# Key and value projections of one turn as 64-row products beside each other, and the maxima between their halves

## The chip, the cores and the metric

One Trainium2 chip, all 8 cores, one launch. Every core runs the same program on its own 256 query rows; no core waits for another. The metric is the time on the device in microseconds, that of the slowest core.

## The reference, cut to what matters

Input `x` is 2048 tokens of 128 features in float32. The kernel computes attention with 16 heads of 64, plus a mixture of experts on the layer-normalised input, plus the residual:

```
xn = layernorm(x)
q, k, v = split(xn @ w_qkv.T)                      # 16 heads of 64
q = q * cos + rotate_half(q) * sin + fenc          # fenc = fourier @ w_fproj.T + b_fproj
k = k * cos + rotate_half(k) * sin + fenc
attn = softmax(q @ k.T / 8);  out = (attn @ v) @ w_out.T + b_out
y = x + out + moe(xn)
```

Keys and values of all 2048 tokens are computed on every core; queries only for its own 256.

## The kernel before

**Numbers in two parts.** Products that need more than one pass are made of a high part and a low part (`xh`, `xl`; `wh`, `wl`; `kh`, `kl`; `qh`, `ql`): three matmuls, high x high, high x low, low x high. So a chunk of keys (128 features of a pair of heads x 512 tokens) is three matmuls of 512 columns with all 128 rows, and a block of values (128 tokens x 256 columns, four heads) is three of 256 columns.

**Turns.** The heads are taken in 8 pairs `p`. A turn `t` handles 256 tokens of keys for one pair, so a pair has 8 turns (8p to 8p+7) and there are 64. In turn t stand:

- `S`: the scores of the turn, 32 matmuls of 64 rows (one head) x 128 x 256 columns. The two heads of a pair sit on rows 0 to 63 and 64 to 127. The scores wait for the exponential of the turn before (`exp_done`), for ScalarE reads `scores_at` in the same banks.
- `O`: attention x values, for two turns together, in every even turn.
- `mx`: maxima. For the next pair of heads, scores of 128 queries x 512 tokens are made roughly once (one matmul per head, 64 rows, 512 columns), and VectorE takes the maximum over each bank (`mparts`). Eight such pairs of matmuls belong to a pair of heads. From them VectorE makes `mwide`, TensorE turns it (`mq`), and ScalarE copies it out, before the first scores of the pair.
- `kk`: keys of one chunk into one of two key banks, in odd turns. VectorE multiplies it with tables (`k_sin`, then the bank itself), and adds `fenc`; a DMA swaps rows of `k_sin` into `k_turn`.
- `kf`, one odd turn later: VectorE adds `k_turn` to the key bank, then ScalarE rounds the bank to `kh`. `kl`, another turn on: VectorE subtracts `kh` from the bank. Only then is the bank free for the keys after the next (`wait_low`).
- `v`: two blocks of values, in odd turns. `qp`: queries of a later pair of heads, six matmuls, once in eight turns. `pj`, `den`: output projection and denominators, once in eight turns.

**Order.** Nothing is scheduled at run time. `make_plan` writes one list, `EVENTS`, and each engine walks it in that order and does what of each event is its own. An engine is in order, so a wait of one event holds all behind it. The lists of places that set the order are the constants with `_AT`: for example maxima of chunk c stand at `MAX_AT`, keys at `KEYS_AT`, the `kf` addition at `WAVES_AT`, `kl` at `LEFT_AT`. In a plain odd turn (33, say) the order is `S(33)`, two `mx`, `kf`, `kk`, `v`; in the even turn behind it `S(34)`, two `mx`, `O(32)`, `O(33)`, then `kl`. The even turn's maxima are the first that read the chunk of `kh` which the odd turn's `kf` completes. In the last turn of a pair (31) it is two `mx`, `S(31)`, `kl`, `v`, `mq`, `kf`, `kk`.

**Banks.** Besides two banks for scores, one for `O` and two for keys there is a ring of three banks for everything else (`mx`, `v`, `qp`, `mq`, ...). Event n of the ring takes bank n modulo 3 and waits until what stood in it is read (`wait_read`, counters `emptied` by reader).

**TensorE** issues all its matmuls through one helper, line 451, so the rows below are told apart by their tiles.

Of the kernel before, what the change touches and what calls it, by code (L numbers as in the profile page):

```python
# [8 lines left out]
ALU = mybir.AluOpType  # L9
# [42 lines left out]
READER = {"xt": "act", "rk": "dve", "hd": "dve", "qp": "dve", "fe": "act", "mx": "dve", "mq": "turn",  # L52
          "v": "act", "ct": "dve", "ex": "dve", "den": "dve", "pj": "dve"}
RING_SLOTS = 3
# [54 lines left out]
MAX_TURNED_AT = -1  # L109
FIRST_VALUES_AT = (0, 0, 0, 1, 1, 3, 3, 5)  # L110

# [6 lines left out]
def make_plan():  # L118
# [59 lines left out]
    for t in sorted({*rows, *cols, *full}):  # L178
        assert t >= 0


        maxima = [ev for ev in rows.get(t, []) if ev[0] == "mx"]
        early = maxima[:2] if len(maxima) > 2 else []
        rows.get(t, []).sort(key=lambda ev: ev[0] != "pj" and ev not in early)
        if t % TURNS == TURNS - 1 and t < ALL:

            order = ("mx", "S")
            rows[t].sort(key=lambda ev: order.index(ev[0]))
            full[t].sort(key=lambda ev: ev[0] != "v")
            at_v = sum(ev[0] == "v" for ev in full[t])  # L190
            if t < ALL - 1:
                full[t].insert(at_v, ("mq", t // TURNS + 1))
        if t < TURNS:

            full.get(t, []).sort(key=lambda ev: ev[0] not in ("fe", "v", "qs", "qh"))
        plan[t] = rows.get(t, []) + cols.get(t, []) + full.get(t, [])
    return plan


# [19 lines left out]
FILL = {ev: n for n, ev in enumerate(FILLS)}  # L219
RING = [ev for ev in EVENTS if in_ring(ev)]  # L220
PLACE = {ev: n for n, ev in enumerate(RING)}

# [12 lines left out]
def block_kernel(nc, x_in, w_in, wv_in, wf_in, wo_in, bo_in, wg_in, wd_in, cos_in, sin_in, swapped_in, four_in,  # L235
                 ident_in, tri_in, earlier_in, out):
    with ExitStack() as ctx:
# [77 lines left out]

        filled = sem("ring_filled")
        emptied = {"low": sem("ring_read_low"), "dve": sem("ring_read_dve"), "act": sem("ring_read_act"), "turn": sem("ring_read_turn")}
# [12 lines left out]
        def slot(ev):  # L330
            return scores_at[:, ev[1] % 2, :] if ev[0] == "xt" else ring[PLACE[ev] % RING_SLOTS]

# [116 lines left out]
        def _(pe):  # L449
# [40 lines left out]
            def values(t):  # L490
# [12 lines left out]
                last.then_inc(values_done, 1)  # L503

            def waves(to, at):
                return mm(to, wf[0:FROWS, :], four[0:FROWS, at], start=False, stop=False)
# [9 lines left out]
            def fill(ev):  # L516
                kind, to = ev[0], slot(ev)
                if in_ring(ev):
                    i = PLACE[ev]
                    if (kind == "mx" and ev[4] == 0 or kind == "pj" and ev[2] == 0) and i + 1 >= RING_SLOTS:  # L520
                        wait_read(pe, RING[i + 1 - RING_SLOTS])
                    if i >= RING_SLOTS:
                        wait_read(pe, RING[i - RING_SLOTS])
                if ev == ("xt", 0):
# [99 lines left out]
            for ev in EVENTS:  # L624
# [7 lines left out]
                elif kind == "dn":  # L632
                    wait_read(pe, RING[PLACE[("den", PAIRS - 1)] - RING_SLOTS])
                    folded_sums(PAIRS - 1, slot(("den", PAIRS - 1)), False)
                elif kind in READER:
                    fill(ev)
# [32 lines left out]
        def _(act):  # L669
# [11 lines left out]
            def handle(ev):  # L681
# [64 lines left out]
                elif kind == "qh":  # L746
                    p = ev[1]
                    act.wait_ge(q_summed, p + 1)
                    if p >= QSETS:
                        act.wait_ge(scores_done, TURNS * (p - QSETS + 1))  # L750
                    act.copy(qh[p % QSETS][:, :], q_sum[:, :]).then_inc(q_high_done, 1)
                elif kind == "mq":
                    p = ev[1]
# [36 lines left out]
        def _(dve):  # L790
# [74 lines left out]
            def handle(ev):  # L865
# [59 lines left out]
                elif kind == "kl":  # L925
# [3 lines left out]
                    dve.wait_ge(k_high_done, n + 1)  # L929
                    dve.tensor_tensor(kl[p % 2][:, at], k_banks[n % 2][:, :], kh[p % 2][:, at].bitcast(F32), ALU.subtract).then_inc(k_rest_done, 1)  # L930
                elif kind == "qp":
                    p = ev[1]
# [192 lines left out]
```

## Time and profile before

| | |
|---|---|
| time, median of 3 runs | 278.48 us (276.68 to 279.75) |
| the profiled execution, its own time | 278.31 us |
| its span, from first to last instruction | 276.5 us on core 0, the slowest |
| the other cores | 271.8 to 274.1 us |
| busy: TensorE, VectorE, ScalarE, GpSimd | 93%, 78%, 50%, 63% |
| DMA queues, share of 16 engines | 24% |

The span is one execution on the slowest core. The profiled execution's own time holds 1.8 us more than its span. The granted clock of TensorE averages 0.988 to 1.000 over the cores.

### The profile page before, as it was taken

What the parts mean: (1) busy time and instruction counts of PE and PEld (TensorE: products, weight loads), DVE (VectorE), ACT (ScalarE), POOL (GpSimd) and SP (SyncE); (2) the same over time, 40 slices, a digit from 0 to 9 for tenths busy, and PEclk for the clock granted to TensorE, in tenths of its full rate; (3) what the DMA queues carried; (4) which work ended last, traced back from release to release, by engine and by line L of the source; (5) the groups of instructions that cost most, each with busy time, mean ns of one, the idle gap of its engine ahead of it and who ended that gap; (6) DMA issues with size and microseconds to landing.
All of it is one profiled execution on the core that took longest, in us unless ns stands there. A gap on an engine that the chain in (4) does not pass through costs nothing.

```text
span 276.5 us, 6258 instructions; the slowest of 8 cores (271.8 to 276.5 us)
## 1 busy us (share of the span) xinstructions
PE 257.0 (93%) x2369; PEld 190.2 (69%) x2369; DVE 214.7 (78%) x425; ACT 138.2 (50%) x252; POOL 175.2 (63%) x118
## 2 busy tenths in 40 slices
PE   7299888899899999999999999999999999899994
PEld 7275546677578767876787678777776776577463
DVE  0778586798887898789878987898779878569472
ACT  2257557454446455545554555455556454555121
POOL 0204503468859985998599859985898677633810
PEclk9779999999999999999999999999999999999999
DMA  5996003511221121113111221122111115000000
GB/s 128 281 276 223 7 1 80 155 29 34 68 58 33 31 76 43 36 29 72 44 36 34 70 50 28 40 66 49 30 40 38 42 42 172 20 0 2 0 4 19
DMA packets 10573, 17.20 MB, mean 62 GB/s; under 512 B 2502, under 2 KB 4264, under 8 KB 10288
## 3 DMA queue, kind: packets, MB, share of 16 engines
q1 hardware_dynamic: 10544, 16.81, 23.6%
q8 instruction: 19, 0.31, 0.5%
q14 instruction: 10, 0.08, 0.1%
HBM read 9.33 MB, written 0.13 MB: 34 GB/s over the span
## 4 chain that ended last, share of the span: by engine, by line
PE 72%; DVE 15%; issue 5%; DMA 4%; ACT 2%; SPq 1%; DVEq 0%; ACTq 0%
PE ring L451 21%; PE scores_at L451 21%; PE oT L451 20%; PE k_bank L451 9%; DVE mparts L944 5%; DMA probs<-in_x 2%; DMA k_turn<-k_sin 2%; DVE k_bank L924 1%; DVE kl L930 1%; SPq L427 1%; DVE cos L837 1%; DVE probs L821 1%; DVE k_sin L911 1%; ACT v L764 1%; DVE k_bank L912 0%
## 5 line engine op out<-in xcount | busy, mean ns | idle before, releaser
L367 POOL TENSOR_TENSOR sums<-sums,probs 128x1024 f32<-128x1024 f32 x45 | 107.2, 2383 | 26.3 <-ACT probs L678 23.8
L944 DVE TENSOR_REDUCE mparts<-ring 128x1 f32<-128x512 f32 x128 | 82.2, 684 | 25.0 <-PE ring L451 24.4
L678 ACT ACTIVATE probs<-scores_at 128x1024 f32<-128x1024 f32 x64 | 66.1, 1033 | 57.4 <-PE scores_at L451 57.4
L451 PE MATMUL oT<-probs,v 128*64 128x256 f32 x512 | 62.5, 385 | 0.0
L451 PEld LDWEIGHTS oT<-probs,v 128*64 128x64 f32 x512 | 33.8, 136 | 21.0 <-issue 6.6
L451 PE MATMUL scores_at<-qh,kh 64*128 64x256 f32 x256 | 41.9, 322 | 0.8 <-ACT mq L756 0.5
L451 PE MATMUL scores_at<-qh,kl 64*128 64x256 f32 x256 | 36.4, 279 | 0.0
L451 PE MATMUL scores_at<-ql,kh 64*128 64x256 f32 x256 | 36.3, 278 | 0.0
L451 PE MATMUL scores_at<-mq,share 64*128 64x256 f32 x256 | 36.1, 277 | 0.0
L451 PEld LDWEIGHTS scores_at<-qh,kh 64*128 64x128 f32 x256 | 24.3, 184 | 14.6 <-issue 12.0
L738 ACT CAST kh<-k_bank 128x512 fp32r<-128x512 f32 x32 | 18.9, 591 | 28.1 <-DVE k_bank L924 23.5
L451 PE MATMUL ring<-kh,qh 64*128 64x512 f32 x128 | 28.7, 442 | 3.9 <-ACT logits L765 1.7
L367 POOL TENSOR_TENSOR sums<-probs 128x1024 f32<-128x1024 f32 x7 | 16.7, 2390 | 17.0 <-ACT probs L678 17.0
L451 PEld LDWEIGHTS scores_at<-ql,kh 64*128 64x128 f32 x256 | 24.4, 186 | 0.3
L451 PEld LDWEIGHTS scores_at<-mq,share 64*128 64x128 f32 x256 | 24.5, 186 | 0.0
L451 PEld LDWEIGHTS scores_at<-qh,kl 64*128 64x128 f32 x256 | 24.4, 186 | 0.0
L912 DVE TENSOR_TENSOR k_bank<-k_bank,cos 128x512 f32<-128x512 f32 x32 | 22.1, 690 | 1.6 <-PE k_bank L451 1.5
L924 DVE TENSOR_TENSOR k_bank<-k_bank,k_turn 128x512 f32<-128x512 f32 x28 | 19.4, 693 | 3.7 <-DMA k_turn<-k_sin 3.7
L911 DVE TENSOR_TENSOR k_sin<-k_bank,swapped 128x512 f32<-128x512 f32 x28 | 19.2, 684 | 3.3 <-PE k_bank L451 3.3
L917 DVE TENSOR_TENSOR k_bank<-k_bank,fenc 128x512 f32<-128x512 f32 x28 | 19.6, 700 | 1.2
L451 PEld LDWEIGHTS ring<-kh,qh 64*128 64x128 f32 x128 | 12.3, 184 | 11.7 <-DVE mparts L944 6.8
L451 PE MATMUL ring<-wvh,xh 128*128 128x256 f32 (+1 forms) x64 | 19.2, 299 | 1.0 <-DVE mparts L944 0.9
(131 smaller groups left out, 427.7 us busy)
## 6 DMA issues: line engine op xcount, KB each, us to landing
k_turn<-k_sin SPq DMA_DIRECT2D x112, 64.0 KB, 2.1
w_raw<-in_w SPq DMA_DIRECT2D x6, 192.0 KB, 2.7
probs<-in_x SPq DMA_DIRECT2D x4, 256.0 KB, 6.6
cos<-in_cos SPq DMA_DIRECT2D x4, 256.0 KB, 10.7
sin<-in_sin SPq DMA_DIRECT2D x4, 256.0 KB, 11.5
swapped<-in_swapped SPq DMA_DIRECT2D x1, 1024.0 KB, 14.8
swapped<-in_wd SPq DMA_DIRECT2D x1, 1024.0 KB, 5.0
probs<-in_four SPq DMA_DIRECT2D x4, 196.0 KB
```

The source lines that it names most:

```text
L367: eng.tensor_tensor(to, to if n > 1 else old, new, ALU.add).then_inc(summed, 1)
L427: sp.dma_start(k_turns[n % 2][to:to + DH // 2, :], k_sins[n % 2][DH * h + 1 - half:DH * (h + 1):2, :])\
L451: return pe.matmul(o, l, r, start=start, stop=stop, skip_group_check=True)
L678: act.activation(probs[:, t % SLOTS, :, :, :].rearrange("p a b c -> p (a b c)"), scores_at[:, :, :].rearrange("p a b -> p (a b)"), ACT.Exp ...
L738: act.copy(kh[p % 2][:, CHUNK * c:CHUNK * (c + 1)], k_banks[n % 2][:, :]).then_inc(k_high_done, 1)
L764: act.copy(v[g % 2][:, s, :], to[:, 0:GROUP * P])
L821: ins = dve.tensor_scalar(x[:, b, :], x[:, b, :], mean_var[:, b, 0:1], stats[:, 2, b:b + 1], ALU.subtract, ALU.mult)
L911: dve.tensor_tensor(k_sins[n % 2][:, :], k, swapped[:, at], ALU.mult).then_inc(k_sined, 1)
L912: dve.tensor_tensor(k, k, cos[:, at], ALU.mult).then_inc(k_roped, 1)
L917: dve.tensor_tensor(k, k, fenc[:, at], ALU.add).then_inc(k_fenced, 1)
L924: dve.tensor_tensor(k, k, k_turns[n % 2][:, :], ALU.add).then_inc(k_summed, 1)
L944: dve.tensor_reduce(mparts[:, OWN_BLOCKS * h + i_q, c:c + 1], to[:, :], AX.X, ALU.max).then_inc(emptied["dve"], 1)
```

## The change

In the odd turns 3 to 39 that have keys of one chunk and one event of values (19 turns), the 128-row products are cut into halves of 64 rows. Keys of the upper rows and values of the lower rows are issued alternately (`ka`, first halves); later keys of the lower rows and values of the upper rows (the events `kk` and `v`, second halves), accumulating in the same banks. The order in such a turn becomes: scores, first halves, the turn's two maxima, second halves. In the turn with queries, first halves of the queries (`qa`) come ahead of the scores and the second ones behind them; the two kinds of query product now have a bank each (`qp`, `qr`), which VectorE reads with one operation each, as before. In the last turn of a pair of heads both maxima stay ahead of the scores; first halves follow the scores, then the turned maxima, also as 64-row products into two banks (`mr`, `mq`), which ScalarE copies out one by one, then the second halves. Second halves wait on a counter `half_done` that the first halves raise. Values of turns 3 and 5 in the first pair are moved to turns 5 and 7, so that one event stands in each.

A ring event no longer takes bank n modulo 3, but the bank whose present content comes first in `EVENTS`; keys' and values' banks are taken at the first halves.

Resulting orders: turn 33 is `S`, `ka`, two `mx`, `kf`, `kk`, `v`; turn 29 is `qa`, `S`, `qr`, `qp`, `ka`, two `mx`, `kf`, `qs`, `kk`, `v`; turn 31 is two `mx`, `S`, `kl`, `ka`, `mr`, `mq`, `kf`, `ql`, `kk`, `v`. Even turns are unchanged.

```diff
@@ -107,7 +107,8 @@
 MAX_TURNED_AT = -1
-FIRST_VALUES_AT = (0, 0, 0, 1, 1, 3, 3, 5)
+FIRST_VALUES_AT = (0, 0, 0, 1, 1, 3, 5, 7)
+JOINT_FROM, JOINT_GROUPS = 3, (0, 1, 2)
@@ -194,7 +195,35 @@
         plan[t] = rows.get(t, []) + cols.get(t, []) + full.get(t, [])
+        if t >= JOINT_FROM and t % 2 and joint_values(full.get(t, [])):
+            plan[t] = side_by_side(t, rows[t], cols.get(t, []), full[t], early)
     return plan
+def joint_values(full):
+    found = [ev for ev in full if ev[0] == "v" and ev[1] in JOINT_GROUPS]
+    return found[0] if len(found) == 1 and any(ev[0] == "kk" for ev in full) else None
+def side_by_side(t, rows, cols, full, early):
+    values = joint_values(full)
+    keys = next(ev for ev in full if ev[0] == "kk")
+    turned = [ev for ev in full if ev[0] == "mq"]
+    queries = [ev for ev in full if ev[0] == "qp"]
+    rest = [ev for ev in full if ev[0] not in ("v", "kk", "mq", "qp")]
+    maxima = [ev for ev in rows if ev[0] == "mx" and ev not in early]
+    row = [ev for ev in rows if ev not in maxima]
+    for ev in queries:
+        at = row.index(("S", t))
+        row[at:at + 1] = [("qa", ev[1]), ("S", t), ("qr", ev[1]), ev]
+    start = ("ka", *keys[1:], *values[1:])
+    if turned:
+        row = maxima + row + cols + [start, ("mr", turned[0][1]), turned[0]]
+    else:
+        row = row + [start] + maxima + cols
+    return row + rest + [keys, values]
@@ -217,8 +246,37 @@
 FILL = {ev: n for n, ev in enumerate(FILLS)}
-RING = [ev for ev in EVENTS if in_ring(ev)]
-PLACE = {ev: n for n, ev in enumerate(RING)}
+JOINT = {ev[1:3]: ("v", *ev[3:5]) for ev in EVENTS if ev[0] == "ka"}
+HALVES = [ev for ev in EVENTS if ev[0] in ("ka", "qa")]
+HALVED = {ev[1] for ev in EVENTS if ev[0] == "qa"}
+TURNED_BY_HALVES = {ev[1] for ev in EVENTS if ev[0] == "mr"}
+def ring_order():
+    out = []
+    for ev in EVENTS:
+        if ev[0] == "ka":
+            out.append(JOINT[ev[1:3]])
+        elif ev[0] == "qa":
+            out += [("qp", ev[1]), ("qr", ev[1])]
+        elif in_ring(ev) and ev not in out:
+            out.append(ev)
+    return out
+def ring_places():
+    place, prior = {}, {}
+    held = [None] * RING_SLOTS
+    for ev in ring_order():
+        at = min(range(RING_SLOTS), key=lambda i: (-1 if held[i] is None else EVENTS.index(held[i]), i))
+        place[ev], prior[ev] = at, held[at]
+        held[at] = ev
+    return place, prior
+PLACE, PRIOR = ring_places()
@@ -502,6 +560,49 @@
+            def wait_place(ev):
+                if PRIOR[ev] is not None:
+                    wait_read(pe, PRIOR[ev])
+            def keys_and_values(p, c, first):
+                _, g, s = JOINT[p, c]
+                k, to = k_banks[(CHUNKS * p + c) % 2], slot(JOINT[p, c])
+                w_k, w_v = slice(P * K, P * (K + 1)), slice(GROUP * P * g, GROUP * P * (g + 1))
+                of_keys, of_values = ROWS if first else ROWS[::-1]
+                high, low = wh[p % 2], wl[p % 2]
+                for j in range(V_BLOCKS[g]):
+                    to_k, to_v = (t[:, OWN * j:OWN * (j + 1)] for t in (k, to))
+                    at = slice(CHUNK * c + OWN * j, CHUNK * c + OWN * (j + 1))
+                    b = slice(P * (V_BLOCKS[g] * s + j), P * (V_BLOCKS[g] * s + j + 1))
+                    for n, (w, x_k, x_v, u) in enumerate(((high, xh, xh, wvh), (high, xl, xh, wvl), (low, xh, xl, wvh))):
+                        start, stop = first and n == 0 and j == 0, not first and n == 2
+                        if first:
+                            mm(to_k, w[of_keys, w_k], x_k[of_keys, at], start, stop)
+                        last_v = mm(to_v, x_v[of_values, b], u[of_values, w_v], start, stop)
+                        if first:
+                            last = last_v
+                        else:
+                            last_k = mm(to_k, w[of_keys, w_k], x_k[of_keys, at], start, stop)
+                if first:
+                    last.then_inc(half_done, 1)
+                else:
+                    last_v.then_inc(filled, 1)
+                    last_k.then_inc(k_filled, 1)
+            def query_halves(p, first):
+                to, to_turned = slot(("qp", p)), slot(("qr", p))
+                upper, lower = ((to, Q), (to_turned, RQ)) if first else ((to_turned, RQ), (to, Q))
+                high, low = wh[p % 2], wl[p % 2]
+                for n, (w, part) in enumerate(((high, xh), (high, xl), (low, xh))):
+                    for row, (o, f) in zip(ROWS, (upper, lower)):
+                        last = mm(o[:, 0:OWN], w[row, P * f:P * (f + 1)], part[row, 0:OWN], first and n == 0, not first and n == 2)
+                        if not first and n == 2:
+                            last.then_inc(filled, 1)
+                if first:
+                    last.then_inc(half_done, 1)
             def waves(to, at):
@@ -516,11 +617,9 @@
                 if in_ring(ev):
-                    i = PLACE[ev]
-                    if (kind == "mx" and ev[4] == 0 or kind == "pj" and ev[2] == 0) and i + 1 >= RING_SLOTS:
-                        wait_read(pe, RING[i + 1 - RING_SLOTS])
-                    if i >= RING_SLOTS:
-                        wait_read(pe, RING[i - RING_SLOTS])
+                    if (kind == "mx" and ev[4] == 0 or kind == "pj" and ev[2] == 0):
+                        wait_place((*ev[:-1], 1))
+                    wait_place(ev)
                 if ev == ("xt", 0):
@@ -630,8 +729,47 @@
                 elif kind == "dn":
-                    wait_read(pe, RING[PLACE[("den", PAIRS - 1)] - RING_SLOTS])
+                    wait_place(("den", PAIRS - 1))
                     folded_sums(PAIRS - 1, slot(("den", PAIRS - 1)), False)
+                elif kind == "ka":
+                    _, p, c, g, s = ev
+                    n = CHUNKS * p + c
+                    wait_place(("v", g, s))
+                    if c == 0:
+                        pe.wait_ge(wl_done, p + 1)
+                    wait_low(pe, n - 2)
+                    if g == 0:
+                        pe.wait_ge(wvl_done, 1)
+                        wait_read(pe, ("xt", s // 2))
+                    keys_and_values(p, c, True)
+                elif kind == "kk" and ev[1:] in JOINT:
+                    pe.wait_ge(half_done, 1 + HALVES.index(("ka", *ev[1:], *JOINT[ev[1:]][1:])))
+                    keys_and_values(ev[1], ev[2], False)
+                elif kind == "v" and ev in JOINT.values():
+                    continue
+                elif kind == "qa":
+                    wait_place(("qp", ev[1]))
+                    wait_place(("qr", ev[1]))
+                    pe.wait_ge(wl_done, ev[1] + 1)
+                    query_halves(ev[1], True)
+                elif kind == "qr":
+                    pe.wait_ge(half_done, 1 + HALVES.index(("qa", ev[1])))
+                    query_halves(ev[1], False)
+                elif kind == "qp" and ev[1] in HALVED:
+                    continue
+                elif kind == "mr":
+                    p = ev[1]
+                    wait_place(ev)
+                    wait_place(("mq", p))
+                    pe.wait_ge(mwide_ready, p + 1)
+                    for i_q in range(OWN_BLOCKS):
+                        at = slice(DH * i_q, DH * (i_q + 1))
+                        for row, to in zip(ROWS, (slot(ev), slot(("mq", p)))):
+                            last = mm(to[:, at], mwide[row, i_q, :, :].rearrange("p h r -> p (h r)"), minus[row, row])
+                            if i_q == OWN_BLOCKS - 1:
+                                last.then_inc(filled, 1)
+                elif kind == "mq" and ev[1] in TURNED_BY_HALVES:
+                    continue
                 elif kind in READER:
@@ -749,6 +887,12 @@
                     act.copy(qh[p % QSETS][:, :], q_sum[:, :]).then_inc(q_high_done, 1)
+                elif kind == "mr" or kind == "mq" and ev[1] in TURNED_BY_HALVES:
+                    p, h = ev[1], kind == "mq"
+                    if p >= 2:
+                        act.wait_ge(scores_done, TURNS * (p - 1))
+                    of_half = mq[p % 2][:, :].rearrange("p (i q) -> p i q", i=OWN_BLOCKS)[:, :, DH * h:DH * (h + 1)]
+                    act.copy(of_half, to[:, 0:P].rearrange("p (i q) -> p i q", i=OWN_BLOCKS)).then_inc(emptied["turn"], 1)
                 elif kind == "mq":
@@ -928,6 +1072,11 @@
                     dve.tensor_tensor(kl[p % 2][:, at], k_banks[n % 2][:, :], kh[p % 2][:, at].bitcast(F32), ALU.subtract).then_inc(k_rest_done, 1)
+                elif kind == "qr":
+                    dve.wait_ge(q_low_done, ev[1])
+                    dve.tensor_tensor(q_turn[:, :], to[:, 0:OWN], sin[:, 0:OWN], ALU.mult).then_inc(emptied["dve"], 1)
+                elif kind == "qp" and ev[1] in HALVED:
+                    dve.tensor_tensor(q_sum[:, :], to[:, 0:OWN], cos[:, 0:OWN], ALU.mult).then_inc(emptied["dve"], 1)
                 elif kind == "qp":
```

## Rows read from the trace of the kernel before

**Rows 1.** The page, part 1: busy time, share of the span, instructions, by engine.

```profile
PE 257.0 (93%) x2369; PEld 190.2 (69%) x2369; DVE 214.7 (78%) x425; ACT 138.2 (50%) x252; POOL 175.2 (63%) x118
```

**Rows 2.** Stretch of eight turns: busy of PE, PEld, DVE, ACT, POOL, clock; its waits.

```profile
129.30:157.10 27.80, 27.61 (x277) 20.90 (x276) 23.95 (x41) 14.78 (x25) 22.38 (x15) 1.00 0.20 47
...
PEld k_bank L451 <- DVE kl L930: 0.2, 1, 0.2
```

**Rows 3.** Timeline, TensorE, turns 32 to 35: start us, duration us, engine, line, operation, tiles.

```profile
158.52 1.95 PE L451 MATMUL oT<-probs,v 128*64 128x256 f32 x16
...
160.40 0.39 PE L451 MATMUL scores_at<-qh,kh 64*128 64x256 f32 x2
...
161.44 0.40 PE L451 MATMUL ring<-kh,qh 64*128 64x512 f32 x2
...
163.36 0.39 PE L451 MATMUL scores_at<-qh,kh 64*128 64x256 f32 x2
...
163.59 0.28 PE L451 MATMUL scores_at<-ql,kh 64*128 64x256 f32 x2
...
163.70 0.28 PE L451 MATMUL scores_at<-qh,kl 64*128 64x256 f32 x2
...
164.54 0.49 PE L451 MATMUL ring<-kh,qh 64*128 64x512 f32 x2
...
164.96 1.95 PE L451 MATMUL oT<-probs,v 128*64 128x256 f32 x16
...
167.72 0.37 PE L451 MATMUL scores_at<-qh,kh 64*128 64x256 f32 x2
```

**Rows 4.** Timeline, VectorE and ScalarE, turn 33.

```profile
161.88 1.29 DVE L944 TENSOR_REDUCE mparts<-ring 128x1 f32<-128x512 f32 x2 [0.81 <-PE ring L451]
...
163.08 0.69 DVE L924 TENSOR_TENSOR k_bank<-k_bank,k_turn 128x512 f32<-128x512 f32 x1
...
163.80 0.59 ACT L738 CAST kh<-k_bank 128x512 fp32r<-128x512 f32 x1 [1.13 <-DVE k_bank L924]
```

**Rows 5.** Timeline, TensorE, VectorE, ScalarE, turn 29, which has queries.

```profile
146.36 0.39 PE L451 MATMUL scores_at<-qh,kh 64*128 64x256 f32 x2
...
147.42 0.39 PE L451 MATMUL ring<-kh,qh 64*128 64x512 f32 x2
...
149.86 0.41 DVE L938 TENSOR_TENSOR q_turn<-ring,sin 128x256 f32<-128x256 f32 x1
149.99 0.59 ACT L738 CAST kh<-k_bank 128x512 fp32r<-128x512 f32 x1 [1.33 <-DVE k_bank L924]
...
150.19 0.41 DVE L939 TENSOR_TENSOR q_sum<-ring,cos 128x256 f32<-128x256 f32 x1
```

**Rows 6.** Timeline, the three engines, turn 31, last of a pair of heads.

```profile
153.30 0.50 PE L451 MATMUL ring<-kh,qh 64*128 64x512 f32 x2
...
155.51 0.68 DVE L930 TENSOR_TENSOR kl<-k_bank,kh 128x512 fp32r<-128x512 f32 x1
...
155.74 0.41 PE L451 MATMUL ring<-minus,mwide 128*128 128x128 f32 x2
...
156.18 0.37 ACT L756 CAST mq<-ring 128x256 fp32r<-128x256 f32 x1 [0.36 <-PE ring L451]
...
156.25 0.50 PE L451 MATMUL k_bank<-xh,wh 128*128 128x512 f32 x1
...
157.14 0.39 PE L451 MATMUL scores_at<-qh,kh 64*128 64x256 f32 x2
```

**Rows 7.** Timeline, TensorE, turns 3 and 4: scores, maxima, next maxima.

```profile
55.69 0.28 PE L451 MATMUL scores_at<-qh,kh 64*128 64x256 f32 x2
...
56.65 0.49 PE L451 MATMUL ring<-kh,qh 64*128 64x512 f32 x2
...
60.58 0.39 PE L451 MATMUL ring<-kh,qh 64*128 64x512 f32 x2
```

More of the change, by code:

```diff
@@ L52 @@
 READER = {"xt": "act", "rk": "dve", "hd": "dve", "qp": "dve", "fe": "act", "mx": "dve", "mq": "turn",
-          "v": "act", "ct": "dve", "ex": "dve", "den": "dve", "pj": "dve"}
+          "mr": "turn", "qr": "dve", "v": "act", "ct": "dve", "ex": "dve", "den": "dve", "pj": "dve"}
 RING_SLOTS = 3
@@ L314, in block_kernel @@
         wh_done, wl_done, wvh_done, wvl_done = sem("wh_done"), sem("wl_done"), sem("wvh_done"), sem("wvl_done")
-        filled = sem("ring_filled")
+        filled, half_done = sem("ring_filled"), sem("half_done")
         emptied = {"low": sem("ring_read_low"), "dve": sem("ring_read_dve"), "act": sem("ring_read_act"), "turn": sem("ring_read_turn")}
@@ L330, in slot @@
         def slot(ev):
-            return scores_at[:, ev[1] % 2, :] if ev[0] == "xt" else ring[PLACE[ev] % RING_SLOTS]
+            return scores_at[:, ev[1] % 2, :] if ev[0] == "xt" else ring[PLACE[ev]]
         def wait_low(eng, n):
```

## The prediction

> **What bounds the kernel now.** I read the page first: TensorE is busy 93% of the span, VectorE 78% [rows 1]. A busy share doesn't say what a moved step costs, so I went on to the stretches of eight turns, of which four in a row are alike (turns 8 to 15 up to 32 to 39): one takes 27.8 us, TensorE works in 27.6 of it and its granted clock is 1.00, the level of 2.4 GHz [rows 2]. The list of waits of such a stretch names only fractions of a microsecond for TensorE, one of them keys waiting 0.2 us for VectorE's `kl` [rows 2]. From there on I read TensorE's timeline beside those of VectorE and ScalarE. The reader should watch one loop in them. It starts at the maxima (`mx`) of an odd turn:
>
> - TensorE starts the pair at 161.44; VectorE reads it from 161.88 (0.44 later), two reductions in 1.20, and only then starts the `kf` addition into the key bank at 163.08, since its queue is in order; ScalarE casts that to `kh` from 163.80 for 0.59; the maxima of the next even turn, which are the first to read this chunk of `kh`, start at 164.54 [rows 3, 4]. So a chain of 164.54 - 161.44 = 3.10 us leads from odd maxima to even maxima.
> - TensorE's own way between the two is keys, values and the scores: scores begin at 163.36, 1.92 after the odd maxima, and take 1.05, so it is there at 2.97 [rows 3]. The chain ends 0.13 later. TensorE looks full, but in this half of the loop VectorE and ScalarE already decide, by a hair.
>
> In the last turn of a pair of heads there is a second such place: TensorE waits for `mwide`, and the keys wait for `kl`, which ends at 155.51 + 0.68 = 156.19; the keys start at 156.25 [rows 6].
>
> **The change part by part.** Turns are named by S(t), the start of their scores. Nineteen odd turns, 3 to 39, are changed. All sums are against the profiled execution: span 276.5, its own time 278.31, so 1.8 lies around the span; the median of the runs shown is 278.48, 0.17 more.
>
> *Half products.* Keys and values of a turn were 3 matmuls of 512 columns and 6 of 256, 3072 columns. They become 24 of 64 rows and 256 columns, in 12 pairs on the two halves of the rows. The nearest row is the scores, also pairs of 64 rows and 256 columns, of which one starts every 0.118 us (163.59 to 163.70 in the rows, and 0.94 for eight) [rows 3]. Thus 6 pairs, the first halves, take 0.71, the second halves 0.71, and the sum is what the full ones took. Bounds: not below 0.71, as the columns are the same; above, 1.42, if the pairs didn't overlap. I take 0.71, since the scores have the very shape.
>
> *Changes of shape removed.* The first scores pair behind a product of 128 rows is 0.23 from the second instead of 0.12 [rows 3], so that entry costs 0.11. In a plain odd turn S(33) to S(34) is 2.96. With everything in 64 rows it would be 1.05 + 0.24 (maxima of 512 columns at the scores' rate) + 12 x 0.118 = 2.71, and the next scores save 0.10 more. That is 0.35 per turn, 6.7 us over 19 turns, if TensorE's own work were the path. The Trainium skill, TensorEngine Tiling (Array Packing), section Key Properties, says that going from one tiling mode to another drains TensorE. The trace agrees that a change costs time, and by that rule alone this change is a gain; that is my first rival.
>
> *Moved maxima, plain turns.* In the code of the change the order of an odd turn is scores, first halves, maxima, second halves. The maxima that opened the chain of 3.10 now come 0.71 later, and what covered the chain is shorter: from maxima to the next even maxima TensorE now has 0.24 + 0.71 + 0.94 = 1.89 of work, so it stands 1.2 us in front of those even maxima, and everything queued behind on its in-order engine (32 values products, then the next odd scores) stands with it. VectorE is idle before odd maxima anyway (0.81 us [rows 4]) and can't use the time: the `kf` addition stands behind the reductions in its queue. Sum from S(33) to S(35): scores with entry 1.05, first halves 0.71, so maxima at 1.76; chain 3.10, at 4.86; from even maxima to S(35) as before 167.72 - 164.54 = 3.18, so 8.04. Before it was 167.72 - 160.40 = 7.32. That is **+0.72**. The next pair of turns (35, 36) has the same form. Two per stretch: +1.44. The saved changes of shape bring nothing here, for they lie inside TensorE's wait.
>
> *Turn with queries (29, 37 and so on).* First query halves come ahead of the scores, the second after them, then first halves of keys and values, then maxima, whose two banks are those of the queries. From S(29) as it was: entry 0.11, query pairs 3 x 0.118 = 0.35, scores 0.94, 0.35 again, so the queries are whole at 1.75 and, with the last matmul's 0.28 less its spacing, read from about 1.96; first halves end at 2.46. VectorE's two query operations are 0.33 apart and the last takes 0.41 [rows 5], so the banks are free at 2.70 and the maxima start at about 2.80. Bounds 2.46 to 2.9. The chain here is 149.99 + 0.59 - 147.42 = 3.16 and 0.15 to TensorE (as from ScalarE's end at 164.39 to 164.54), 3.31, for one more small reduction lies in it. Even maxima at 6.11. Then a start behind a wait, 0.42 (164.54 to 164.96), and the values, 1.88 (158.52 to 160.40) [rows 3]: the next maxima at 8.41, where they stood at 153.30 - 146.36 = 6.94 [rows 5, 6]. **+1.47.**
>
> *Last turn of a pair of heads (31, 39 and so on).* Let its maxima start at 0 (153.30). Before: turned maxima (`mq`) at 2.44, keys at 2.95, next scores at 3.84 [rows 6]. The first halves now stand ahead of the turned maxima, and they write the key bank that `kl` of this turn still reads. VectorE reaches `kl` only behind reductions and `mwide`: end at 2.89, so the first halves start at 2.95, and TensorE, free since 0.34 + 0.94, stands 1.6. Turned maxima at 3.66. ScalarE starts 0.44 after them [rows 6] and now has two copies, of at most 0.37 each, taken as 0.57 together (an estimate between one copy and two in line, 0.37 to 0.74): end at 4.67, scores at 4.82. TensorE's own way (3.66 + 0.24 + 0.71 = 4.61) is hidden by that. **+0.98**, bounds 0.8 to 1.2.
>
> *Scores of the first turn of a pair of heads* lose their entry: -0.10. Its `kl`, on which the first halves of turn 33 wait, ends about 4.1 after S(32) by the same order of work, with the halves due at 3.16 + 1.05 = 4.21: hidden, but with 0.1 only.
>
> *The rest at nothing.* Query products are split as the others. The extra wait on `half_done` is one on TensorE itself, behind a maxima pair of 0.24, and costs at most 0.1 where the 1.2 wait hides it. ScalarE's `v` copies and the weight casts move with `kh` and stay ahead of the next exponential that TensorE needs. DMAs are the same and are issued no earlier than the key operations before them. The choice of the bank read first gives the old order wherever no halves stand.
>
> *Sum.* A stretch: 1.44 + 1.47 + 0.98 - 0.10 = 3.79. Four stretches (S(8) to S(40)): 15.2. In turns 3 and 4 the maxima already stand 60.58 - 56.65 = 3.93 apart and those of turn 3 start 1.0 after its scores [rows 7]; with the new order 1.76 + 3.10 = 4.86 against 4.89, nothing. Turns 5 to 7: 1.47 + 0.98 = 2.45. S(40): -0.1. Total +17.5, so 278.3 + 17.5 = **295.8 us**.
>
> **The rivals.**
> 1. *TensorE's own path decides* (the other side). The changes of shape go, and the chain to `kh` closes in time: 278.3 - 6.7 = 271.6. For it: 93% busy and no long waits. Against it: the 3.10 chain beside 1.89 of cover. It decides only if the chain were shorter than 1.89. Chance 0.07.
> 2. *The keys' bank is not waited for in the last turns*, because `kl` is done by the time: turned maxima at 2.44, scores at 2.44 + 0.44 + 0.57 + 0.15 = 3.60, so -0.24 instead of +0.98, five times: 289.7. Against it: the keys' wait on `kl` in rows 2 and 6. Chance 0.12.
> 3. *The halves don't overlap*, because the two of a pair read and write different tensors: 0.71 more in each first half, 19 x 0.71 = 13.5 on the path; the second halves are hidden by the wait of 1.2. About 309. Chance 0.05.
> 4. *Nothing moves*, the gain and the loss cancel: 278. Chance 0.04.
>
> **How the numbers follow.** The forecast has 0.72. A measurement of this kernel tells about 1% from no change. Faster by over 1% is rival 1, 0.07; within 1%, 0.04; slower, 0.89. The unknown costs around the forecast (maxima of query turns 0.3 earlier, copies 0.2 either way, five times each, pairs at 0.14 instead of 0.118 on 19 turns, +2.5) make it 292 to 300; rival 2 is taken in, so the range is 287 to 300.
>
> **What would show it.** In the profile of the changed kernel: the even maxima start 3.1 us after the odd ones, with TensorE idle about 1.2 before them and `kh` as the releaser; S(33) to S(35) 8.0 instead of 7.3; a stretch of eight turns 31.6 instead of 27.8; in last turns about 1.6 idle ahead of the first halves, which end as VectorE's `kl` ends; half pairs 0.118 apart; scores behind second halves without the 0.11 entry. It would be wrong if the even maxima came less than 2.5 after the odd ones, if VectorE took the `kf` addition ahead of the reductions, or if the wait showed up, but work behind it shrank to make up for it.

## The result and the profile after

| | before | after | forecast |
|---|---|---|---|
| median | 278.91 us (276.68 to 279.75, 4 runs) | 301.56 us (298.47 to 302.32, 4 runs) | 295.8 |
| ratio | | 1.081 (95%: 1.068 to 1.093) | 1.063 |
| span of the slowest core | 276.5 us | 300.3 us | |

The sign was right, the size wasn't: the change costs 22.7 us instead of 17.5, and 301.56 lies above the range, which ended at 300. In some executions the cores of one die run at a lower clock, and here and below the ratios leave such runs out, while medians and ranges hold all of them. The page of the changed kernel, on core 6, part 1, beside [rows 1]: TensorE has as much to do as before and stands longer.

```profile
PE 259.5 (86%) x2694; PEld 198.2 (66%) x2694; DVE 215.4 (72%) x425; ACT 137.5 (46%) x257; POOL 175.3 (58%) x118
```

A stretch of eight turns on core 4, where nothing disturbs it (columns as in [rows 2]): 31.8 us instead of 27.8, with less TensorE work in it.

```profile
142.10:173.90 31.80, 26.98 (x348) 21.63 (x346) 24.09 (x42) 14.79 (x26) 22.51 (x15) 1.00 0.17 41
```

From S(24) to S(32) it is 172.23 - 140.47 = 31.76, so 3.95 more than before; the forecast was 3.79. The plain pair of turns 33 to 35 on that core, the timeline of TensorE, VectorE and ScalarE, which answers to [rows 3, 4]:

```profile
175.38 0.39 PE L509 MATMUL scores_at<-qh,kh 64*128 64x256 f32 x2
...
176.43 0.35 PE L509 MATMUL k_bank<-xh,wh 64*128 64x256 f32 x1
...
177.21 0.42 PE L509 MATMUL ring<-kh,qh 64*128 64x512 f32 x2
...
177.45 0.38 PE L509 MATMUL ring<-wvh,xh 64*128 64x256 f32 x1
...
177.64 1.29 DVE L1093 TENSOR_REDUCE mparts<-ring 128x1 f32<-128x512 f32 x2 [1.36 <-PE ring L509]
...
178.26 0.29 PE L509 MATMUL scores_at<-qh,kh 64*128 64x256 f32 x2
...
178.84 0.69 DVE L1068 TENSOR_TENSOR k_bank<-k_bank,k_turn 128x512 f32<-128x512 f32 x1
...
179.57 0.59 ACT L876 CAST kh<-k_bank 128x512 fp32r<-128x512 f32 x1 [1.91 <-DVE k_bank L1068]
...
180.30 0.50 PE L509 MATMUL ring<-kh,qh 64*128 64x512 f32 x2 [0.92 <-ACT kh L876]
...
180.73 1.95 PE L509 MATMUL oT<-probs,v 128*64 128x256 f32 x16
...
183.49 0.37 PE L509 MATMUL scores_at<-qh,kh 64*128 64x256 f32 x2
```

Scores at 175.38, first halves at 176.43, maxima at 177.21. The reductions start 0.43 later, `kf` at 178.84, `kh` at 179.57, and the next maxima at 180.30: 3.09 after the odd ones, with the wait for ScalarE's `kh` named. TensorE is through with its own work about 1.1 us earlier. S(33) to S(35) is 8.11 (forecast 8.04, before 7.32). In the next pair it is 7.14 from S(27) at 151.74 to the query halves at 158.88, where S(27) to S(29) was 6.46 before: +0.68. The turn with queries, against [rows 5]:

```profile
158.88 0.39 PE L509 MATMUL ring<-xh,wh 64*128 64x256 f32 x2
...
161.18 0.41 DVE L1079 TENSOR_TENSOR q_sum<-ring,cos 128x256 f32<-128x256 f32 x1
...
161.65 0.50 PE L509 MATMUL ring<-kh,qh 64*128 64x512 f32 x2
...
164.32 0.59 ACT L876 CAST kh<-k_bank 128x512 fp32r<-128x512 f32 x1 [2.80 <-DVE k_bank L1068]
...
165.05 0.50 PE L509 MATMUL ring<-kh,qh 64*128 64x512 f32 x2 [1.25 <-ACT kh L876]
...
167.36 0.50 PE L509 MATMUL ring<-kh,qh 64*128 64x512 f32 x2
```

Query halves at 158.88; VectorE's second query operation frees the bank at 161.59, and the maxima follow at 161.65, 2.77 behind the start (forecast 2.80). Even maxima wait until 165.05, and the next maxima stand at 167.36, 8.48 behind the start (forecast 8.41, before 6.94). The last turn, against [rows 6]:

```profile
169.56 0.68 DVE L1074 TENSOR_TENSOR kl<-k_bank,kh 128x512 fp32r<-128x512 f32 x1
...
170.39 0.36 PE L509 MATMUL k_bank<-xh,wh 64*128 64x256 f32 x1 [1.58 <-DVE kl L1074]
...
171.18 0.32 PE L509 MATMUL ring<-minus,mwide 64*128 64x64 f32 x4
...
171.42 0.39 PE L509 MATMUL k_bank<-xh,wh 64*128 64x256 f32 x1
171.52 0.43 ACT L895 CAST mq<-ring 128x128 fp32r<-128x128 f32 x2 [1.64 <-PE ring L509]
...
172.23 0.28 PE L509 MATMUL scores_at<-qh,kh 64*128 64x256 f32 x2
```

`kl` ends at 170.24, the first halves start at 170.39, 3.03 after the maxima of 167.36, and have waited 1.58. The next scores stand at 172.23, 4.87 after those maxima (forecast 4.82, before 3.84).

So far the trace is the forecast. What it lacks is in the same view of core 6, for the first turn behind a last one, and for the whole stretch:

```profile
142.58:147.14 4.56, 4.56 (x37) 3.07 (x36) 3.88 (x6) 1.70 (x3) 1.91 (x2) 0.66 0.16 35
142.58:175.68 33.10, 28.26 (x348) 22.49 (x347) 24.23 (x41) 14.63 (x26) 22.30 (x14) 0.95 0.17 40
```

The granted clock is 0.66 in the mean of S(24) to S(25), which takes 4.56 instead of the 3.16 of core 4. The records of the clock show why: for 3.41 us at a time it is at half speed, 1.2 instead of 2.4 GHz. Such a stretch is called a fall below, and a stretch of eight turns without one undisturbed. On core 6 falls start at 77.45, 142.31 and 207.16, each about 4.4 behind S(7), S(23) and S(39), so some 1.6 us after the long wait of a last turn has ended. Of the 40 last turns with first halves (five on each of eight cores) 15 are followed by a fall: none on core 4, one to three on the others. The third fall of core 6 begins 0.46 ahead of S(40), and so costs 0.2 in S(32) to S(40) already:

```profile
175.68:207.62 31.94, 27.09 (x348) 21.76 (x346) 24.03 (x41) 14.93 (x26) 22.65 (x16) 0.99 0.18 41
```

### The profile page after: what moved, and what is told of

Read it like the earlier page. It is cut to its first block, busy times and chain, and to the rows that moved or that the text cites. A ratio compares the mean times of both kernels' runs of the same rounds, so it can differ in the third digit from the quotient of the medians.

```text
span 300.3 us, 6931 instructions; the slowest of 8 cores (291.8 to 300.3 us)
## 1 busy us (share of the span) xinstructions
PE 259.5 (86%) x2694; PEld 198.2 (66%) x2694; DVE 215.4 (72%) x425; ACT 137.5 (46%) x257; POOL 175.3 (58%) x118
## 4 chain that ended last, share of the span: by engine, by line
PE 60%; DVE 22%; issue 8%; ACT 5%; DMA 4%; SPq 1%; DVEq 0%; ACTq 0%
PE ring L509 20%; PE oT L509 19%; PE scores_at L509 14%; DVE mparts L1093 9%; PE k_bank L509 6%; DVE k_bank L1068 4%; ACT kh L876 3%; DMA probs<-in_x 2%; DMA k_turn<-k_sin 2%; SPq L485 1%; DVE kl L1074 1%; DVE cos L981 1%; DVE probs L965 1%; DVE q_turn L1077 1%; DVE k_sin L1055 1%
## 5 line engine op out<-in xcount | busy, mean ns | idle before, releaser
L509 PE MATMUL oT<-probs,v 128*64 128x256 f32 x512 | 63.7, 391 | 0.0
L509 PE MATMUL ring<-kh,qh 64*128 64x512 f32 x128 | 30.4, 466 | 19.1 <-ACT kh L876 15.2
L509 PE MATMUL scores_at<-qh,kh 64*128 64x256 f32 x256 | 40.3, 309 | 0.8 <-issue 0.5
L509 PE MATMUL k_bank<-xh,wh 64*128 64x256 f32 (+1 forms) x89 | 29.2, 329 | 9.4 <-DVE kl L1074 6.3
L509 PE MATMUL scores_at<-mq,share 64*128 64x256 f32 x256 | 37.1, 284 | 0.0
L509 PE MATMUL ring<-wvh,xh 64*128 64x256 f32 (+2 forms) x102 | 31.2, 306 | 0.9 <-DVE mparts L1093 0.9
L509 PE MATMUL ring<-wvh,xl 64*128 64x256 f32 (+2 forms) x102 | 28.7, 282 | 0.0
L509 PE MATMUL ring<-wvl,xh 64*128 64x256 f32 (+2 forms) x102 | 28.5, 280 | 0.0
L509 PE MATMUL k_bank<-xl,wh 64*128 64x256 f32 (+1 forms) x89 | 26.7, 300 | 0.0
L509 PE MATMUL k_bank<-xh,wl 64*128 64x256 f32 (+1 forms) x89 | 26.7, 300 | 0.0
```

The costliest lines, as they stand in the source:

```text
L509: return pe.matmul(o, l, r, start=start, stop=stop, skip_group_check=True)
```

## Experiments

**The maxima back ahead of the halves.**

```diff
-        row = row + [start] + maxima + cols
+        row = row + maxima + [start] + cols
```

> The changed kernel with one line altered: in plain and query turns the maxima stand again ahead of the first halves; all half products stay. Theory (moved maxima open the chain to kh 0.71 us later, the halves themselves cost nothing): the plain pair S(33) to S(35) falls from 8.1 to 7.3-7.4, even maxima wait at most 0.3 us, a stretch of eight turns takes about 30 instead of 31.9, the time is 287 to 292. Rival (the half products themselves are the cost, by not overlapping or by their waits): stretch at 31.5 or more, time 298 to 302. Second halves now follow first halves at once, so their own wait shows here: up to 0.2 per turn.

Measured: 293.75 us, ratio 1.046 (1.035 to 1.057). Beside this run and the next three (`kf` first, last turns old, waits filled) the kernel before took 281.0 us, 2 more than beside the result. So differences of times between groups of runs hold to about 2 us; what the traces show per stretch doesn't depend on it. Timeline of core 2, turns 33 to 35, TensorE:

```profile
170.62 0.39 PE L509 MATMUL scores_at<-qh,kh 64*128 64x256 f32 x2
...
171.68 0.39 PE L509 MATMUL ring<-kh,qh 64*128 64x512 f32 x2
...
173.65 0.29 PE L509 MATMUL scores_at<-qh,kh 64*128 64x256 f32 x2
...
174.77 0.50 PE L509 MATMUL ring<-kh,qh 64*128 64x512 f32 x2
...
177.96 0.37 PE L509 MATMUL scores_at<-qh,kh 64*128 64x256 f32 x2
```

S(33) to S(35) is 7.34, and the maxima are 3.09 apart as before, but now TensorE works in between. Undisturbed stretches take 29.99. One moved line carries 1.8 of the 4 us of a stretch, without touching a product. The time is above the expected 292: one to three falls per core stand behind last turns on this kernel too (core 6 has one), and the kernel before is 2 us up as well.

**VectorE: `kf` ahead of both reductions.** Its list of events is no longer that of the others:

```diff
+        if 3 <= t < 40 and t % 2 and moved and ("S", t) in events and not any(ev[0] == "mq" for ev in events):
+            events = [ev for ev in events if ev not in moved]
+            at = 0
+            events[at:at] = moved
```

> The changed kernel, TensorE's order untouched; only VectorE handles the kf addition ahead of the two reductions in odd turns 3 to 39 that are not the last of a pair of heads. Theory (the chain reductions, kf, kh is what even maxima wait for): the wait of 1.1 to 1.4 us ahead of even maxima goes, S(33) to S(35) is about 6.9, a stretch of eight turns 28.1 to 28.6, the time 280 to 285. Rival (even maxima wait for something else, such as their banks, or the halves are slow): time stays within 1% of 301.

Measured: 298.33 us (294.95 to 301.23, 5 runs), no ratio; the two runs that one could rest on took 294.95 and 294.98. That is far from the 280 to 285 of the theory. It comes near the rival's time, but not for the rival's reason: the wait went, and others took its place. Core 1, turns 33 and 34, VectorE and TensorE:

```profile
167.91 0.70 DVE L1085 TENSOR_TENSOR k_bank<-k_bank,k_turn 128x512 f32<-128x512 f32 x1 [0.84 <-DMA k_turn<-k_sin]
...
168.01 0.42 PE L526 MATMUL ring<-kh,qh 64*128 64x512 f32 x2
...
170.02 0.39 PE L526 MATMUL ring<-kh,qh 64*128 64x512 f32 x2
```

The even maxima start at 170.02, 2.01 after the odd ones at 168.01, without a wait. But `kf` waited 0.84 for its DMA, the reductions queue behind it, and in turns with queries so do the query operations, which hold the maxima's banks. S(33) to S(35) was 7.27 on this core, the stretch S(24) to S(32) 29.8. Falls, and on cores 4 to 7 a clock of 0.81 for 11 to 20 us at a time, add to the time of other cores. This kernel confirms what even maxima wait for, and that one can't simply put `kf` first.

**VectorE: `kf` between the two reductions,** TensorE's order untouched. `maxima` holds the first `mx` of the turn, so `kf` goes behind one reduction.

```diff
+            at = events.index(maxima[-1]) + 1
+            events[at:at] = moved
```

> The changed kernel whole, TensorE's order untouched, VectorE's kf addition between the two reductions of an odd turn (not ahead of both, where it waited for its DMA). Theory (even maxima wait for reductions, kf, kh in a row): one reduction less in the chain takes 0.6 off the wait, S(33) to S(35) 7.5 instead of 8.1, query turns 0.6 shorter too, stretch about 30.1 instead of 31.9, time 291 to 295. Rival (the wait is for banks, or the DMA again): S(33) to S(35) stays at 7.9 or more.

Measured: 293.44 us, ratio 1.052 (1.045 to 1.058). Core 6, turns 17 and 18, the three engines:

```profile
109.15 0.43 PE L527 MATMUL ring<-kh,qh 64*128 64x512 f32 x2
...
109.58 0.69 DVE L1111 TENSOR_REDUCE mparts<-ring 128x1 f32<-128x512 f32 x1 [1.36 <-PE ring L527]
...
110.19 0.69 DVE L1086 TENSOR_TENSOR k_bank<-k_bank,k_turn 128x512 f32<-128x512 f32 x1
...
110.79 0.68 DVE L1111 TENSOR_REDUCE mparts<-ring 128x1 f32<-128x512 f32 x1
...
110.91 0.59 ACT L894 CAST kh<-k_bank 128x512 fp32r<-128x512 f32 x1 [1.31 <-DVE k_bank L1086]
...
111.64 0.51 PE L527 MATMUL ring<-kh,qh 64*128 64x512 f32 x2 [0.32 <-ACT kh L894]
```

From maxima to maxima 111.64 - 109.15 = 2.49, where it was 3.09: as much less as one reduction takes (two take 1.29, one 0.69). Undisturbed stretches take 30.48 (expected 30.1). S(17) to S(19) is 7.79 instead of 8.1, where 7.5 was expected: less than the 0.6 won, since the second reduction is later and the output projection then waits 0.2 to 0.3 for a bank.

**Last turns in the old form.**

```diff
-        if t >= JOINT_FROM and t % 2 and joint_values(full.get(t, [])):
+        if t >= JOINT_FROM and t % 2 and t % TURNS != TURNS - 1 and joint_values(full.get(t, [])):
```

> The changed kernel with the last turns of a pair of heads (7, 15, 23, 31, 39) in their old form: full products, values, turned maxima, keys. Theory (first halves there wait for VectorE's kl): S(31) to S(32) falls from 4.54 to 3.5, five times, so 5.2 us less from that, 296 if the clock drops remain and 292 if they go with the long wait. Rival (that wait is made good later in the loop): within 1% of 301.

Measured: 292.86 us, ratio 1.044 (1.023 to 1.064). Core 2, S(24) to S(32):

```profile
132.78:163.52 30.74, 27.32 (x329) 21.33 (x329) 24.04 (x41) 14.60 (x25) 22.48 (x15) 1.00 0.18 42
```

30.74 instead of 31.75 in every stretch, S(31) to S(32) 3.49 instead of 4.54, and no core has a fall in turns 7 to 40. The drop of 8.7 us is more than five times 1.04, which is 5.2; the rest, 3.5, is what the missing falls leave room for, within the 2 us between groups of runs.

**Waits filled.** The changed kernel, and useless matmuls where TensorE waits:

```diff
+            def idle(n):
+                for _ in range(n):
+                    mm(oT[:, OWN:2 * OWN], share[:, 0:P], share[:, :], start=False, stop=False)
...
+                if 4 <= now < 40 and now % 2 == 0 and now % TURNS and kind == "mx" and ev[4] == 0:
+                    idle(6)
+                elif kind == "ka" and now % TURNS == TURNS - 1:
+                    idle(12)
```

> The changed kernel plus matmuls of no use (128 rows x 256 columns, constants, into an unused half of the oT bank): 6 ahead of the maxima of even turns that are not the first of a pair of heads, 12 ahead of the first halves in last turns, turns 4 to 39. They fit into waits of 1.1 to 1.7 us. Theory for what lies beyond my forecast (TensorE's waits let its granted clock fall to half for some 3.4 us at a time, 1.5 us each, up to three times on the slowest core): mean clock 0.98 to 1.00 on all cores between turns 8 and 39, stretches of eight turns 31.9 on every core, none of 33, time 296 to 298. Rival (clock falls for another reason, or the excess is something else): 301 to 303, with the same falls.

Measured: 296.85 us, ratio 1.059 (1.048 to 1.070). Core 6:

```profile
138.08:169.83 31.75, 31.23 (x379) 25.39 (x376) 24.03 (x41) 14.74 (x26) 22.52 (x15) 1.00 0.18 41
```

More matmuls, and 4.7 us less than the changed kernel. All stretches from S(8) to S(40) on all cores take 31.73 to 31.77, and no core has a fall there. Then the two places apart, `idle(12)` alone and `idle(6)` alone:

> The changed kernel with useless matmuls (12, constants, unused bank half) only ahead of the first halves of last turns, which wait 1.6 us for VectorE's kl; the waits of 1.1 to 1.4 ahead of even maxima stay empty. Theory (the clock falls that cost 4 to 5 us beyond the waits come from the long wait of last turns, as they stand right behind it and went away with it): no fall in turns 8 to 39 on any core, stretches 31.75, time 296 to 298. Rival (falls come from the sum of waits around): some falls remain, 299 to 302.

> The same with the useless matmuls only ahead of even maxima (6 each), the wait of last turns empty. Theory of the last turns: falls remain, one to three on most cores, time 299 to 302. Rival of the sum of waits: fewer or no falls, 296 to 299.

Measured: 297.08 us (the three runs in the ratio: 296.17 to 297.36), ratio 1.067 (1.058 to 1.077), and 299.45 (298.65 to 300.77), ratio 1.077 (1.071 to 1.084); the kernel before took 278.53 beside both. Core 6 of the first, S(24) to S(32), then core 6 of the second:

```profile
137.42:169.17 31.75, 28.51 (x360) 23.08 (x358) 24.04 (x41) 14.72 (x26) 22.45 (x15) 1.00 0.18 41
```

```profile
139.64:172.61 32.97, 30.84 (x364) 24.76 (x364) 24.14 (x41) 14.54 (x25) 22.23 (x14) 0.96 0.17 39
```

With the long waits filled no core has a fall in turns 7 to 40, though the waits of 0.9 to 1.3 ahead of even maxima stay empty. With only those filled, every core has one to three, all behind last turns. The wait of last turns is the one that matters.

**Half products of keys and values alone.** Maxima ahead; the loop that halves the queries is taken out, and last turns are in the old form by the condition of that experiment. The line of the order:

```diff
-        row = row + [start] + maxima + cols
+        row = row + maxima + queries + [start] + cols
```

> Half products for keys and values alone, in plain and query turns, behind the maxima (first and second halves back to back); queries whole, last turns in the old form. Theory: no long wait is left, so the clock doesn't fall in turns 8 to 39; S(33) to S(34) is 3.03, not 2.71, since the second halves can't start until the first are done (0.34 measured with the maxima first), so the halves give back what the shapes save; a stretch of eight turns 28.2 to 28.6, the time 1 to 1.5% above the kernel before. Rival (half products gain once the maxima are back in place): stretch under 27.6, time under the kernel before.

Measured: 279.70 us, ratio 1.004 (1.001 to 1.008), where 1 to 1.5% more was expected; stretches of 28.21 and no fall in turns 7 to 40. Timeline of core 2, turn 33, the last key product of the first halves and the first two of the second ones, between maxima and scores:

```profile
162.16 0.39 PE L506 MATMUL ring<-kh,qh 64*128 64x512 f32 x2
...
162.99 0.28 PE L506 MATMUL k_bank<-xh,wl 64*128 64x256 f32 x1
...
163.33 0.38 PE L506 MATMUL k_bank<-xh,wh 64*128 64x256 f32 x1
...
163.55 0.28 PE L506 MATMUL k_bank<-xl,wh 64*128 64x256 f32 x1
...
164.14 0.28 PE L506 MATMUL scores_at<-qh,kh 64*128 64x256 f32 x2
```

Products stand 0.118 apart within the halves, so they do overlap in pairs. But from 162.99 to 163.33 there is 0.34 instead of 0.12, for the second halves wait until the first are written, and the next one follows only 0.22 later. That is 0.33 a turn, what the saved changes of shape are worth (0.35), and S(25) to S(27) takes 7.33 as in the kernel before. Nearly all of the 0.40 by which the stretch is longer lies in the turn with queries, S(29) to S(30), 4.13 instead of 3.69; why was not looked into. With the wait split by half banks the gap might be covered; this wasn't tried, as products of both row halves would then write one bank without order between them.

**The same with `kf` between the reductions.**

> The previous kernel, and VectorE handles the kf addition between the two reductions of an odd turn, turns 3 to 39. Theory: the chain to kh is 2.5 instead of 3.1, below TensorE's own way, so even maxima wait for nothing: S(33) to S(35) 7.0 to 7.1 instead of 7.33, stretch 27.8 to 28.1, time within 1% of the kernel before. Rival (a bank or VectorE as a whole is the limit): no change against the previous one.

Measured: 279.91 us, ratio 1.004 (1.000 to 1.009); undisturbed stretches fall from 28.21 to 27.91.

**The kernel before, with `kf` between the reductions,** and nothing else:

> The kernel before, and nothing but VectorE's kf addition between the two reductions. Theory: even maxima wait 0.12 less and the values products behind them start 0.09 sooner, S(33) to S(35) 7.1 instead of 7.32, stretch 27.4, 1.5 to 2 us less in all, at the edge of what can be told. Rival: the second reduction is now 0.6 later and the bank it frees is waited for; no change or slower.

Measured: 278.09 us, ratio 0.997 (0.994 to 1.000, 12 runs). Core 6, S(24) to S(32):

```profile
125.67:153.06 27.39, 27.22 (x277) 20.74 (x277) 23.95 (x41) 15.06 (x25) 22.39 (x15) 1.00 0.21 47
```

27.39 instead of 27.81 where nothing disturbs, though some stretches of other cores show up to 28.3, as in the kernel before. It is the fastest version of the study, by 0.3%, at the edge of what can be told.

## Why the prediction missed, step by step

- *The chain from odd maxima to `kh` and even maxima* held: 3.10 forecast, 3.09 measured, and 2.49 with one reduction taken out, 2.01 between maxima with `kf` first. The two plain pairs cost +0.79 and +0.68 instead of +0.72 each.
- *Turn with queries*: +1.54 instead of +1.47; the banks of the queries hold the maxima as said.
- *Last turn*: +1.03 instead of +0.98. First halves wait for `kl`. What ends it was wrong: ScalarE's two copies take 0.43 together, not 0.57, and TensorE's second halves, 0.81 long, end last.
- *Half products at 0.71 each*: right for first halves that wait for nothing (turn 27: 152.77 to 153.48, 0.71), too low elsewhere. Second halves take 0.81 (177.45 to 178.26), as the pair behind a wait on `half_done` is 0.1 late. I had priced that wait as hidden. In plain turns it is; in last turns it isn't. First halves close behind the end of `kl` take 0.78 or 0.79: in turn 31 (170.39 to 171.18), and in turn 33 (176.43 to 177.21), where `kl` ends at 176.27 and the forecast called it hidden "with 0.1 only".
- *The sum*: stretches +3.95 instead of +3.79 (0.79 + 0.68 + 1.54 + 1.03 - 0.10 = 3.94), times four. The first eight turns took 33.40 on core 5, where they took 31.07:

```profile
38.52:69.59 31.07, 28.99 (x262) 21.56 (x262) 25.80 (x44) 17.80 (x27) 20.14 (x13) 1.00 0.30 79
```

```profile
37.25:70.65 33.40, 28.65 (x316) 22.48 (x315) 25.81 (x44) 16.83 (x27) 21.14 (x13) 1.00 0.28 74
```

That is +2.33, forecast +2.45. With S(40) early by 0.1 the waits and products come to 18.0, against 17.5 forecast. The kernel with its long waits filled runs at 297.08, 18.5 above the kernel before. So without the falls the time would have come out 1.3 us above the forecast and inside the range.

- *The step that failed* is the last turn's "TensorE ... stands 1.6". I counted a wait of TensorE at its own length. It costs more: falls come behind it. By the medians they add 301.56 - 297.08 = 4.5 us, by the ratios (1.081 against 1.067) 3.7. In the trace core 6, the slowest, has three, and from S(8) to S(48) they cost 4.4 us, about 1.5 each. That takes the time out of the range. No term and no rival stood for it, and the range's upper end held the spacing of the matmuls and ScalarE's copies only. The rows of before couldn't price it, since they show a clock of 1.00 in the stretch. But the page of before does show the clock low early in the span, in slices 2 and 3, from a slice on in which TensorE is busy only a fifth, and I didn't read that as a bound:

```profile
PE   7299888899899999999999999999999999899994
...
PEclk9779999999999999999999999999999999999999
```

- *Chance in the profiled spans*: core 6 reaches S(0) at 43.35, the slowest core of before at 41.82. These 1.5 of the 23.8 us between the two spans lie ahead of every changed turn; with 18.0 for waits and products and 4.4 for falls that is the difference.

The Trainium skill, TensorE: Matmul & The Clock Gate, section HAM oscillation — how this bites in real kernels, tells of a kernel whose waits for DMA between groups of matmuls bring the lower clock back, paid again at each gap. The trace agrees in kind, with 3.41 us at half clock at a time, behind waits that are shorter than that kernel's; but here 15 of 40 waits are followed by a fall, not each.

- *Rival 1* (TensorE's own path decides) fell. The changes of shape cost what was said, 0.10 to 0.11 each, but all of it is inside waits, and where the waits are taken away the halves' own wait of 0.33 returns it. *Rival 2* fell: the wait on `kl` is there, 1.58. *Rival 3* fell: pairs 0.118 apart. *Rival 4* (nothing moves) fell with the ratio of 1.081.

What stays open: why the falls come behind only some of the last turns, and on some cores more often than on others. Cores 1, 2 and 6 have them behind turns 7, 23 and 39, core 5 behind 15 and 31, core 4 nowhere.

## What to carry to other kernels

Before moving work on a full engine, look for a chain through other engines that starts in the moved region: work placed ahead of its first link lengthens the loop by all of its time, work placed behind it is cover. An engine that is 93% busy may have its loop closed by another with 0.1 us to spare. And price a new wait of TensorE twice, once for its length and once for the clock behind it; a few useless matmuls in the longest wait tell the two apart, and cost nothing here: an undisturbed stretch takes 31.75 with and without them.

## What the runs showed of the hardware

- Waits of 1.6 us ahead of TensorE, one in eight turns, within a loop that keeps TensorE about 85% busy, were followed by a fall in 15 of 40 cases: 3.41 us at half clock, about 1.5 us of time, up to three per core. Filling that one wait with 12 matmuls (1.5 us more TensorE work in a stretch, 28.51 against 26.98) removed all of them; filling three others of 0.9 to 1.3 us in eight turns did not.
- A matmul that waits for an earlier one of TensorE itself started 0.34 after it instead of 0.12, and the next one came 0.1 late as well.
- Pairs of 64-row products on the two row halves started 0.118 us apart, whether the two of a pair read the same tensors (scores) or different ones (keys and values). The first pair behind a product of 128 rows was 0.23 from the second.
